# q and k change places in a fused attention and state-space kernel: q filled two units ahead, k one unit ahead

**Profile.** How to read it: one execution, slowest core, us unless ns; L and a number is a source line. 1 busy time by engine, 2 the same in 40 slices (tenths; PEclk the granted TensorE clock), 3 DMA queues, 4 the chain that set the end, 5 groups by cost and what they waited for, 6 DMA issues and landing times.

```text
span 604.5 us, 9392 instructions
## 1 busy us (share of the span) xinstructions
PE 521.1 (86%) x2992; PEld 447.8 (74%) x2992; DVE 449.4 (74%) x907; ACT 360.4 (60%) x794; POOL 323.1 (53%) x259
## 2 busy tenths in 40 slices
PE   4967799899899899979989979787479999999991
PEld 1546697688788788867968869676468888888881
DVE  2849678887757887867878859798989865556557
ACT  4896677678767767848758767686224433222320
POOL 3554857777856777767768675555542022222200
PEclk9797999899989999979989979797569999999997
DMA  9100400000210000030003000000011011110002
GB/s 278 53 1 1 140 0 2 1 1 2 96 43 0 0 0 0 4 135 0 0 0 104 0 1 2 0 2 1 13 40 54 1 52 53 54 52 0 0 1 70
DMA packets 16235, 18.96 MB, mean 31 GB/s; under 512 B 2248, under 2 KB 12624, under 8 KB 16208
## 3 DMA queue, kind: packets, MB, share of 16 engines
q1 hardware_dynamic: 15104, 16.00, 8.3%
q10 hardware_dynamic: 1104, 2.62, 1.2%
HBM read 17.57 MB, written 1.05 MB: 31 GB/s over the span
## 4 chain that ended last, share of the span: by engine, by line
PE 31%; issue 28%; POOL 23%; DVE 13%; ACT 3%; DMA 1%; POOLq 1%; DVEq 0%; SPq 0%; ACTq 0%
PE bank L245 8%; PE bank L247 8%; PE bank L246 8%; POOL y_m L1368 7%; POOL pT L1359 5%; POOL whl L1372 3%; POOL qk L1354 2%; POOL rs L1346 2%; PE bank L302 1%; DVE hb L945 1%; PE bank L318 1%; DVE lt L860 1%; DVE lt L859 1%; POOL wo_hl L1428 1%; DVE bn L969 1%
## 5 line engine op out<-in xcount | busy, mean ns | idle before, releaser
L1368 POOL TENSOR_TENSOR y_m<-y_m,hb 128x512 f32<-128x512 f32 x64 | 85.1, 1330 | 66.0 <-DVE hb L950 66.0
L945 DVE TENSOR_TENSOR_SCAN hb<-dA,hb 128x512 f32<-128x512 f32 x64 | 89.3, 1395 | 2.0
L245 PE MATMUL bank<-whl,xhl 128*128 128x512 f32 x192 | 86.0, 448 | 4.1 <-POOL whl L1372 3.5
L1359 POOL TENSOR_TENSOR pT<-pT,causal 128x256 f32<-128x256 f32 x64 | 63.6, 1000 | 48.3 <-ACT pT L665 48.2
L247 PE MATMUL bank<-whl,xhl 128*128 128x512 f32 x192 | 77.7, 405 | 0.0
L246 PE MATMUL bank<-whl,xhl 128*128 128x512 f32 x192 | 77.3, 403 | 0.0
L1413 POOL TENSOR_TENSOR whl<-wraw,whl 128x1536 fp32r<-128x1536 f32 x8 | 28.0, 3499 | 84.2 <-DVE whl L1070 84.2
L939 DVE TENSOR_TENSOR hb<-du,bank 128x512 f32<-128x512 f32 x64 | 43.6, 681 | 31.0 <-PE bank L341 31.0
L302 PE MATMUL bank<-ident,qk 128*128 128x128 f32 x256 | 40.9, 298 | 29.8 <-POOL qk L1354 25.4
L673 ACT ACTIVATE dA<-delta,a_cur 128x255 f32<-128x255 f32 x128 | 59.3, 528 | 6.3 <-DVE hb L945 3.7
L767 ACT ACTIVATE dA<-bank 128x512 f32<-128x512 f32 x32 | 19.2, 598 | 69.7 <-PE bank L247 69.7
(11 more groups left out here) (173 smaller groups left out, 1524.1 us busy)
## 6 DMA issues: line engine op xcount, KB each, us to landing
wraw<-in_experts SPq DMA_DIRECT2D x8, 768.0 KB, 4.8
wraw<-in_wkqv SPq DMA_DIRECT2D x9, 512.0 KB, 6.4
wo_raw<-in_woT SPq DMA_DIRECT2D x4, 512.0 KB, 3.3
wraw<-in_wkqv ACTq DMA_DIRECT2D x3, 512.0 KB, 8.8
y_acc<-in_x SPq DMA_DIRECT2D x1, 1024.0 KB, 8.8
out<-xn SPq DMA_DIRECT2D x4, 256.0 KB, 2.2
o_s<-in_xT ACTq DMA_DIRECT2D x1, 512.0 KB, 4.1
qT<-in_xT ACTq DMA_DIRECT2D x1, 512.0 KB, 5.9
```

The lines of the kernel that those rows point to most:

```text
L245: pe.matmul(dst, s[HI], m[HI], start=n == 0, stop=False)
L945: dve.tensor_tensor_scan(h, dA[:, j % 2].rearrange("p c t -> p (c t)"), h, 0.0, ALU.mult, ALU.add).then_inc(s_scan, 1)
L1359: pool.tensor_tensor(d, d, bcast(causal[:, :].rearrange("p (o t) -> p o t", o=1), [P, 2, P]), ALU.mult).then_inc(s_masked, 1)
L1368: pool.tensor_tensor(y, y, hb[:, j % 2], ALU.add).then_inc(s_ysum, 1)
```

**Starting point.**

| | before |
|---|---|
| median of 3 runs | 606.61 us |
| profiled execution, its time | 606.23 us |
| its span in the trace | 604.5 us |
| mean granted TensorE clock | 0.922 of full |
| TensorE matmul busy | 521.1 us (86%) |
| VectorE busy | 449.4 us (74%) |
| ScalarE busy | 360.4 us (60%) |
| GpSimd busy | 323.1 us (53%) |

**Computes.**

```python
q, k = rmsnorm(x @ wq.T, q_norm_w), rmsnorm(x @ wk.T, k_norm_w)   # 16 heads of 128, eps 1e-6
q, k = apply_rope(q, cos, sin), apply_rope(k, cos, sin)           # angle by head: one factor c*c + s*s remains per pair
scores = einsum("bhtd,bhsd->bhts", q, k) * 128 ** -0.5
scores = 50 * tanh(scores / 50)
attn = softmax(where(causal, scores, -inf))
out = einsum("bhts,bhsd->bhtd", attn, v) @ wo.T
x = layernorm(x + out)                                            # x: 4 x 256 x 256
# then x = layernorm(x + ssm(ctx, x)); x = layernorm(x + top2_of_8_experts(x))
```

**Change tried.** Both q tiles are now filled two units ahead and both k tiles one unit ahead. In each unit the transposes of the next unit's q stand where those of k stood, and those of k where those of q stood. GpSimd makes the q factors at the start of the unit, scales q between the masks, and makes the k factors ahead of the fourth mask, each by a power over 8 columns in place of one over 16. The mean's divisor, the cap and the score's scale go into the factor column that scales k's copies, and the epsilon is a 129th column of the squares, so the two operations ahead of the power are gone. The weight splits of q and k move with them.

```diff
--- before.py
+++ after.py
@@ -32,21 +32,21 @@
 KM = M // P
 CAP = 50.0
 RMS_EPS, LN_EPS = 1e-6, 1e-5
-CAP_SCALE = DH ** -0.5 / CAP
+SCORE_SCALE = DH ** 0.5 / CAP
 MAGIC = float(0x5F3759DF)
 HI, LO = 0, 1
 LOW = 64
-K, Q, V = 0, 1, 2
-FILLS = [(K, 0), (Q, 0), (K, 1), (Q, 1), (V, 0), (V, 1)]
+Q, K, V = 0, 1, 2
+FILLS = [(Q, 0), (Q, 1), (K, 0), (K, 1), (V, 0), (V, 1)]
 NF = len(FILLS)
 
 
-K_TURN, O_TURN, Q_TURN, Y_TURN, TURNS, EVACS, FIRST = 0, 2, 4, 6, 7, 6, 4
+Q_TURN, O_TURN, K_TURN, Y_TURN, TURNS, EVACS, FIRST = 0, 2, 4, 6, 7, 6, 4
 NEWTON = 3
 CHAIN = 3 + 3 * NEWTON
 
 
-def build(nc, xT, x, wkqv, woT, qw, kw, cosT, sinT, ctxT, in_projT, channels, x_projT,
+def build(nc, xT, x, wqkv, woT, qw, kw, cosT, sinT, ctxT, in_projT, channels, x_projT,
           dt_projT, gate, experts, out):
     with ExitStack() as ctx:
         def sb(name, shape, dt=F32):
...
@@ -303,12 +301,12 @@
                 last.then_inc(s_turned, 1)
 
             def turn_k(V_, t, n):
-                pe.wait_ge(s_copied, V_ * NF + (2 * t + 1))
-                turns(n, qk[:, 2 * t])
+                pe.wait_ge(s_copied, V_ * NF + (t + 3))
+                turns(n, qk[:, 2 + t])
 
             def turn_q(V_, t, n):
                 pe.wait_ge(s_scaled, V_ * 2 + (t + 1))
-                turns(n, qk[:, 2 * t + 1])
+                turns(n, qk[:, t])
 
             def scores(U, h):
                 if h == 0:
@@ -425,11 +423,11 @@
 
                 def ahead(f):
                     if f >= 2 and after:
-                        fill(U + 1, (u + 1) % B, f, first if f == 4 else None)
+                        fill(U + 1, (u + 1) % B, f, first if f in (2, 4) else None)
                     if f < 2 and after2:
                         if f == 0 and u == 0:
                             pe.wait_ge(s_xsplit, 2 * KD)
-                        fill(U + 2, (u + 2) % B, f, second)
+                        fill(U + 2, (u + 2) % B, f, second if f == 0 else None)
 
                 if ending and u >= 2:
                     pe.wait_ge(s_b[u - 2], 1)
@@ -449,17 +447,17 @@
                 values(U, u, 2)
                 if after:
                     pe.wait_ge(s_evac, evacs)
-                    turn_k(U + 1, 0, n0 + K_TURN)
+                    turn_q(U + 1, 0, n0 + Q_TURN)
                     pe.wait_ge(s_yadd, U + 1)
-                    turn_k(U + 1, 1, n0 + K_TURN + 1)
+                    turn_q(U + 1, 1, n0 + Q_TURN + 1)
                 ahead(5)
                 values(U, u, 3)
                 spread(U, i, u, 2)
                 ahead(0)
                 if after:
-                    pe.wait_ge(s_evac, evacs + (K_TURN + 1))
+                    pe.wait_ge(s_evac, evacs + (Q_TURN + 1))
                     turn_o(U, 0, n0 + O_TURN)
-                    pe.wait_ge(s_evac, evacs + (K_TURN + 2))
+                    pe.wait_ge(s_evac, evacs + (Q_TURN + 2))
                     turn_o(U, 1, n0 + O_TURN + 1)
                 else:
                     turn_o(U, 0, n0)
@@ -469,7 +467,7 @@
                 if after:
                     for t in range(NT):
                         pe.wait_ge(s_olow, U * NT + (t + 1))
-                        turn_q(U + 1, t, n0 + Q_TURN + t)
+                        turn_k(U + 1, t, n0 + K_TURN + t)
                 if not after:
                     project_out(U, i, u, n0 + 2)
                     pe.wait_ge(s_copied, U * NF + NF)
...
@@ -553,14 +551,15 @@
                 else:
                     if not (isinstance(U, int) and U == 0 and f < 2):
                         act.wait_ge(s_squared, U * 4 + (f - 1))
-                    act.activation(squares[:, f % 2, :], proj[f % 2][:, :], ACT.Square).then_inc(s_raised, 1)
+                    act.activation(squares[:, f % 2, :, 0:DH], proj[f % 2][:, :].rearrange("p (h d) -> p h d", h=G),
+                                   ACT.Square).then_inc(s_raised, 1)
                     act.activation(qk[:, f, :], proj[f % 2][:, :], ACT.Copy).then_inc(s_copied, 1)
 
 
             for k in range(KD):
                 act.dma_start(xT_raw[k], xT[k * P:(k + 1) * P, :]).then_inc(s_x, 16)
             for x_ in range(3):
-                act.dma_start(wq_raw[:, x_], wkqv[0, x_].rearrange("(k p) n -> p k n", p=P)).then_inc(s_wraw[x_], 16)
+                act.dma_start(wq_raw[:, x_], wqkv[0, x_].rearrange("(k p) n -> p k n", p=P)).then_inc(s_wraw[x_], 16)
 
             def high_x(half):
                 for k in range(KD):
...
@@ -654,10 +653,12 @@
                 last.then_inc(s_evac, 1)
 
             def softcap(U, u, h):
+                if h == 0:
+                    act.wait_ge(s_knorm, U + 1)
                 act.wait_ge(s_scores, U * 4 + (h + 1))
-                act.activation(pT[:, h, 0:T], score[h % 2][:, 0:T], ACT.Tanh, scale=rs[:, u % 2, 0, h:h + 1])
+                act.activation(pT[:, h, 0:T], score[h % 2][:, 0:T], ACT.Tanh, scale=rs[:, u % 2, 2, h:h + 1])
                 act.activation(pT[:, h, T:T + P], score[h % 2][:, T:T + P], ACT.Tanh,
-                               scale=rs[:, u % 2, 2, h:h + 1]).then_inc(s_tanh, 1)
+                               scale=rs[:, u % 2, 3, h:h + 1]).then_inc(s_tanh, 1)
 
             def exps(U, h):
 
@@ -717,10 +718,8 @@
                 exps(U, 3)
                 ahead(4)
                 if after:
-                    if u == B - 1:
-                        act.wait_ge(s_fcur, i + 2)
-                    copy_k(0, n0 + K_TURN, count + K_TURN)
-                    copy_k(1, n0 + K_TURN + 1, count + (K_TURN + 1))
+                    for t in range(NT):
+                        copy_turned(qT, t, n0 + Q_TURN + t, count + (Q_TURN + t))
                 decay(U, u, 2)
                 ahead(5)
                 decay(U, u, 3)
@@ -734,8 +733,10 @@
                     gate(2)
                     copy_x2(1)
                 if after:
+                    if u == B - 1:
+                        act.wait_ge(s_fcur, i + 2)
                     for t in range(NT):
-                        copy_turned(qT, t, n0 + Q_TURN + t, count + (Q_TURN + t))
+                        copy_k(t, n0 + K_TURN + t, count + (K_TURN + t))
                 ahead(1)
                 if after:
                     if u == B - 1:
...
@@ -841,11 +842,10 @@
 
             def squares_of(U, par, x_):
 
-                if x_ == 0 and not (isinstance(U, int) and U < 2):
-                    dve.wait_ge(s_stat, U - 1)
+                if x_ in (0, 2) and not (isinstance(U, int) and U < 2):
+                    dve.wait_ge(s_knorm if x_ else s_qnorm, U - 1)
                 dve.wait_ge(s_raised, U * 4 + (x_ + 1))
-                dve.tensor_reduce(ss[:, par, x_, :], squares[:, x_ % 2, :].rearrange("p (h d) -> p h d", h=G),
-                                  mybir.AxisListType.X, ALU.add).then_inc(s_squared, 1)
+                dve.tensor_reduce(ss[:, par, x_, :], squares[:, x_ % 2], mybir.AxisListType.X, ALU.add).then_inc(s_squared, 1)
 
             def chain_steps(x, y, t, first, final, s, at):
 
@@ -1115,11 +1115,12 @@
 
                 scan_in(U, u, 0)
                 beside(early)
+                weights(Q, 2)
                 scan(U, 0)
                 beside(early)
                 if splits and u == B - 1:
                     dve.wait_ge(s_evac, U * EVACS + FIRST)
-                    dve.tensor_scalar(f_cur[:, :], f_s[:, ds(i * G + G, G)], 1.0, None, ALU.mult).then_inc(s_fcur, 1)
+                    dve.tensor_scalar(f_cur[:, :], f_s[:, ds(i * G + G, G)], SCORE_SCALE, None, ALU.mult).then_inc(s_fcur, 1)
                 scan_out(U, 0)
                 if u == 0:
 
@@ -1135,12 +1136,11 @@
                     dve.wait_ge(s_copied, U * NF + NF)
                     expert_high(0, 1)
                 beside(early)
-                weights(K, 3)
                 ahead(3)
                 invert_z(U, 1)
                 beside(early)
                 norm_o(U, 1)
-                weights(Q, 4)
+                weights(K, 4)
                 beside(early)
                 scan_in(U, u, 1)
                 beside(early)
...
@@ -1336,21 +1335,22 @@
                                pattern=[[-1, P]], channel_multiplier=1).then_inc(s_const, 1)
             pool.wait_ge(s_const, 1)
 
-            def norm_factors(U, par):
+            def q_factors(U, par):
+
+                pool.wait_ge(s_squared, U * 4 + 2)
+                pool.tensor_tensor(rs[:, par, 0:2], ss[:, par, 0:2], mhalf[:, :, :], ALU.pow).then_inc(s_qnorm, 1)
+
+            def k_factors(U, par):
 
                 pool.wait_ge(s_squared, U * 4 + 4)
-                pool.tensor_tensor(nx[:, :, :], ss[:, par], msc[:, 0], ALU.mult).then_inc(s_nx, 1)
-                pool.wait_ge(s_nx, U * 2 + 1)
-                pool.tensor_tensor(nx[:, :, :], nx[:, :, :], msc[:, 1], ALU.add).then_inc(s_nx, 1)
-                pool.wait_ge(s_nx, U * 2 + 2)
-                pool.tensor_tensor(rs[:, par], nx[:, :, :], mhalf[:, :, :], ALU.pow).then_inc(s_stat, 1)
```

(68 more changed lines are left out.)

**Outcome.** New time over old: 0.969, so faster.

The changed kernel took 588.08 us, median of four runs (587.09 to 589.05), beside 606.77 us for the kernel before: a ratio of 0.969, 95% interval 0.967 to 0.972, 18.7 us faster. The forecast was 596 us, from 585 to 606.5.

What follows compares the result with a forecast made beforehand. The prediction saw no engine full in the attention loop: TensorE, the busiest, stops for things GpSimd makes late, mostly scaled q. Its sum was 606.6 - 25.4 + 7.5 + 7.4 = about 596 us, range 585 to 606.5 us.

Steps and rivals of the forecast that it cites:

- 15 equal units: Loop: 15 of the 16 units prepare a next one; the mask and k-copy costs were each counted 15 times alike.
- The exchange removes the waits for scaled q: End of each unit: TensorE's 25.4 us in 25 stops for GpSimd's scaled q should go nearly whole.
- the exchange's terms: Attention loop: 25.4 us of q waits saved, 7.5 us given back to later masks and 7.4 us to k's copies.
- The constants folded: GpSimd ahead of the power: folding takes away two small operations; no time was given for them.
- The neighbouring statement: GpSimd's powers: one over 8 columns takes about 1.46 us, half of 2.91, so two cost the same as before.
- The later masks: First mask, behind the q power: some 1.0 us later, about half hidden by TensorE's queue; 15 times 0.5, 7.5 us lost.
- the scalings ahead of the third and fourth masks: GpSimd between masks: they fall mostly into its 48.2 us of waiting for ScalarE's exponentials; nothing counted.
- The copies of k: End of unit: k's copies replace q's, so the output projection waits 0.49 us longer, 15 times, 7.4 us lost.
- The way to the slower side: Masks delayed every unit, nothing hidden: 31 us against 25.4 saved, about 612 us; slower by over 0.2% had chance 0.16.

**Why the prediction was right, and where its sum was wrong.**

The forecast, 596 us and faster, held in direction, and the measured 588.1 us lies in its range of 585 to 606.5 us; but its sum has no term for the folded constants, the larger part of the gain, and it spread the rest over 15 equal units.

**The main cause.** GpSimd works one queue in order, and in the kernel before each unit ran at the pace of one serial road in it: the second sum of y, two small operations, a power of 2.91 us, two scalings of 2.04 us together, and only then TensorE's transposes of q, the output projection and the next unit. What the change takes off that road it gains, less what it puts ahead of the masks. Taken apart, the exchange of q and k without the folded constants takes 598.9 us, 8.1 us less than the 607.0 us of before; the folded constants without the exchange take 592.6 us, 14.4 us less; both take 588.1 us, 18.7 us less. So the fold, two operations of 0.22 us and their gaps in each unit, is the larger part of the gain: 14.4 us by itself, 18.7 - 8.1 = 10.6 us on top of the exchange.

**The exchange removes the waits for scaled q: right for the waits, not for the units.** TensorE's waits for scaled q fell from 25.4 to 1.6 us. The sum of the exchange's terms, 25.4 less 7.5 and 7.4, was 10.5 us, and the exchange alone gave 8.1. That nearness is in part luck: with the exchange alone TensorE's stops ahead of the matmuls with v grew from 11.5 to 26.8 us, twice what the prediction allowed, and its busy time over the 15 units fell from 330.2 to 323.1 us, which the prediction did not count. It also took 15 equal units. With the exchange alone the first unit of the second group went from 26.0 to 22.8 us and the second from 21.8 to 21.3, and the fourth grew from 21.7 to 24.4. In the first unit of a group the exchange gains because GpSimd there also makes the low part of the output weights, 2.40 us, which stood ahead of the norm factors: TensorE's wait was 3.4 us. Moving that one operation in the kernel before, with q and k in their old places, gave 592.9 us and first units of 21.9 us. With the constants folded as well it gave 579.9 us, some 8 us below the changed kernel. The exchange was one way to clear the road, and not the cheapest.

**The constants folded: no term of their own.** The prediction noted that two small operations go and gave them no time. They were on the path: with the fold alone the second, third and fourth units of the second group fell by 0.62, 0.61 and 0.59 us. This is the step that failed most, by the 10.6 us that the fold is worth on top of the exchange. The neighbouring statement, that two powers over 8 columns cost the same as one over 16, was off: 1.64 us each, 3.28 us against 2.91.

**The later masks: 7.5 us in 15 equal parts, measured 6.0 us in few.** The prediction put the q power ahead of the first mask, where GpSimd was idle only 0.44 us, and let TensorE's queue hide half of the rest; no run shows that half. TensorE's waits put down to the masks inside the loop went from 3.2 to 16.5 us, one of 5.2 us in the loop's first unit, 2.6 us in the third units, 0.9 us in the fourth, and none in the second. But 7.3 us of this only changed its name. In the kernel before, the same matmuls of the third units waited as long, 2.6 us, for VectorE, and these waits for VectorE fell from 8.3 to 1.0 us. Both together grew from 11.5 to 17.5 us. The 0.44 us was the idle time of the fourth unit alone; in the first to third units of the second group of before it was 0.72, 2.29 and 0.84 us. In the second it is longer than the 1.64 us of the power (timeline of POOL, 140 to 245 us, kernel before):

```profile
175.47 2.03 POOL L1359 TENSOR_TENSOR pT<-pT,causal 128x256 f32<-128x256 f32 x2 [2.29 <-ACT pT L665]
```

The prediction counted nothing for the scalings ahead of the third and fourth masks, since GpSimd waited 48.2 us for ScalarE's exponentials. That wait went to 7.9 us, but the time was not free: GpSimd now waits 37.2 us more for VectorE ahead of the sums of y. In the fourth unit, where a 2.38 us weight split stands in the same stretch, the queue runs without a gap from the last sum of y to the fourth mask. That unit grew from 21.66 to 23.26 us with the change, and with the kernel's small operations put back ahead of the powers, 0.56 us twice, by a further 1.15 us, to 24.41.

**The copies of k: 7.4 us forecast, 4.3 us measured**, in 13 waits of the output projection of 0.4 us at most.

**TensorE's shorter busy time: not counted.** Inside the loop TensorE's time not busy fell from 376.8 - 334.3 = 42.5 us to 360.3 - 327.0 = 33.3 us, that is by 9.2 us, near the 10.5 us by which the forecast's terms lower the time. The other 7.2 us of the loop's 16.5 us are shorter busy time for the same matmuls, and the granted clock rose from 0.93 to 0.97. In the first unit of the second group of before, after the stop of 3.37 us, matmuls of the output projection start 0.22 us apart in place of 0.12, at a granted clock of 0.50 in place of 1.00; over the whole unit it is 0.93 before, 1.00 after. The Trainium skill, "TensorE: Matmul & The Clock Gate", Part 1, describes a gate that halves TensorE's 2.4 GHz after idling and gives it back after sustained work; the trace agrees with 0.22 against 0.12 us. How much of the 7.2 us the clock gave was not measured by itself, and it is not always worth time: with the fold and the moved operation, without the exchange, two third units took 24.85 us at a granted clock of 1.00 and 24.93 us at 0.93.

**The way to the slower side** had the masks delayed in every unit with nothing hidden, 31 us. The matmuls behind the masks waited 6.0 us more in all, and in the second units not at all.

**What to carry to other kernels.**

When an engine that works its queue in order sits on the way from one unit to the next, ask what stands on that serial road in each kind of unit, not what the average unit waits: here one 2.40 us operation in one unit of four and two 0.22 us operations in all of them were worth about 14 us each. Moving a stage elsewhere in the same queue leaves its time in front of something else; with the same folded constants, letting the 2.40 us operation fall into a known gap made the kernel 27.1 us faster, and the exchange 18.7. When a wait shrinks, look at what else the same instruction waited for before calling the time won or lost: of 13.3 us more for the masks, 7.3 us had been waits for VectorE. A stop of TensorE can be dearer than its length: behind the one of 3.37 us the output projection's matmuls started 0.22 us apart in place of 0.12 from 168.9 to 172.3 us, right ahead of the next unit's scores.

**What the runs showed of the hardware that was not expected.**

GpSimd's power took 2.91 us for 16 columns and 1.64 us for 8, while a multiply of 16 columns took 0.22 us. A straight line through these two widths, an estimate, gives 0.16 us a column and about 0.37 us besides.

An operation of GpSimd and the scan of VectorE can hold each other up. In the kernel before, the 0.22 us multiply took 1.13 us when it began at 161.57 us, inside a scan that ran from 161.21 to 162.69 us; it ended at 162.70. The scan took 3.38 us, not some 1.2, when it began 0.08 us after a weight split of 2.37 us. With the constants folded alone, a power that began inside a scan took 3.85 us in place of 2.91. The other way round a scan that began 0.35 us after a power took its usual 1.23 us; in the loop of the kernel before eleven scans began inside a power, and all took 1.22 or 1.23 us. The scan reads two operands from SBUF; the Trainium skill, "GPSIMD Engine Reference", "Key points", says that GpSimd shares its SBUF interfaces with VectorE and contends with VectorE's instructions that take two SBUF inputs. The three slowed operations agree with it; the power followed by a scan does not show it. The slowed scan is also behind the third unit's stop of TensorE in the kernel before (timeline of all engines, 201 to 213 us; VectorE empties the bank, L960, only behind the scan, at 209.01 us):

```profile
205.46 2.37 POOL L1372 TENSOR_TENSOR whl<-wraw,whl 128x1024 fp32r<-128x1024 f32 x1
205.54 3.38 DVE L945 TENSOR_TENSOR_SCAN hb<-dA,hb 128x512 f32<-128x512 f32 x1
...
209.58 0.54 PE L329 MATMUL bank<-v_s,pT 128*128 128x129 f32 x2 [2.60 <-DVE o_s L960]
```

What these hold-ups cost the whole kernel was not measured by itself.
